# A decoder layer on eight cores: a new order of the first half, and pieces between scores and products

### What does this kernel compute?

```python
# x (16, 56, 256), ctx (16, 1500, 256), mask (16, 1500)
q, k, v = rope(x @ Wq + bq), rope(x @ Wk + bk), x @ Wv + bv    # 16 heads, 8 key/value heads
keep = topk(sigmoid(x @ Wr + br), 28)                          # per head, keys that stay
a = softmax(where(keep, q @ k.T / 4, -inf)) @ v
x = layernorm(x + a @ Wo + bo)
q2, k2, v2 = x @ Wq2.T + bq2, ctx @ Wk2.T + bk2, ctx @ Wv2.T + bv2
p = softmax(clip(where(mask, clip(q2 @ k2.T / 4, -50, 50), -1e4), -50, 50))
delta = norm(rs * ((p @ v2) @ Wo2.T + bo2)) * g + b
x = layernorm(x + delta)
h = silu(quantized(rmsnorm(x)) @ ternary(Wup).T)               # 256 -> 1024
x = layernorm(x + x + (h @ ternary(Wdown).T) * gamma)
```

### Which lines change?

The value weights of the self-attention travel with the constants in one transfer, and that product stands right behind the routing, ahead of the context pieces; ScalarE takes both its copies. There are 5 warming products at the start instead of 14, and twice 2 instead of 6 later. The bias of queries and keys is added first. The masks, the parts of the pieces and the low parts are reordered. The first high copy goes to GpSimd and the third to ScalarE. 13 pieces stand before the cycles instead of 16, in a new order of keys and values; the magnitudes of the up weights go into cycles 0 to 3. In each cycle the pieces stand between the scores and the products.

```diff
-BEFORE = 16
-LATE = (2, 1, 1, 2, 2, 1, 1, 2, 2, 2, 2, 2)
-DOWN_MAGNITUDES = (0, 1, 1, 2)
-LOWS = {3: 0, 4: 3, 5: 7}
-SUMS_AT = 3
-TERNARY_AT = (4, 5, 5, 6, 6, 9, 9, 10)
+BEFORE = 13
+LATE = (2, 2, 2, 2, 2, 2, 2, 2, 2, 2, 2, 1)
+UP_MAGNITUDES = (0, 1, 2, 3)
+DOWN_MAGNITUDES = (0, 1, 2, 2)
+LOWS = {4: 1, 5: 3}
+SUMS_AT = 4
+TERNARY_AT = (5, 6, 6, 8, 9, 9, 10, 10)
...
-WARM_FIRST, WARM_LOAD, WARM_OUT, WARM_NORM = 14, 6, 3, 23
+WARM_FIRST, WARM_TURN, WARM_OUT, WARM_NORM = 5, 2, 3, 23
...
-        VALUES = range(2, PIECES)
-        ORDER = [(n, r) for n in range(CHUNKS) for r in ((*VALUES, 0, 1) if n < 2 else (0, 1, *VALUES))]
+        ORDER = [(0, 2), (0, 3), (0, 4), (0, 5), (0, 0), (0, 1), (1, 2), (1, 3), (1, 0), (1, 1), (2, 0), (1, 4), (1, 5),
+                 (2, 1), (2, 2), (3, 0), (2, 3), (3, 1), (2, 4), (4, 0), (2, 5), (4, 1), (3, 2), (5, 0), (3, 3),
+                 (5, 1), (3, 4), (3, 5), (4, 2), (4, 3), (4, 4), (4, 5), (5, 2), (5, 3), (5, 4), (5, 5)]
...
-            sp.dma_start(wv1[:, :, :], w_v1).then_inc(wv1_in, 16)
...
+                te.wait_ge(set_ones, 1)
+                te.wait_ge(brow_in, 16)
+                te.matmul(S[2][:, 0:384], ones[0:1, :], brow[0:1, 0:384], start=True, stop=False)
                 te.wait_ge(first_in, 16)
                 for k in range(KD):
-                    te.matmul(S[2][:, 0:384], xTt[:, k, :], w1[:, k, :], start=k == 0, stop=False)
-                te.wait_ge(set_ones, 1)
-                te.wait_ge(brow_in, 16)
-                te.matmul(S[2][:, 0:384], ones[0:1, :], brow[0:1, 0:384], start=False, stop=True).then_inc(qk_ready, 1)
+                    mm = te.matmul(S[2][:, 0:384], xTt[:, k, :], w1[:, k, :], start=False, stop=k == KD - 1)
+                mm.then_inc(qk_ready, 1)
...
             queries_keys()
             route()
-            keep_warm(S[0], WARM_LOAD)
+            self_values()
+            keep_warm(A[1], WARM_TURN)
+            turn_queries_keys()
+            keep_warm(A[1], WARM_TURN)
+            self_scores()
             parts(0, 2, (0,))
-            turn_queries_keys()
             parts(2, 4, (0,))
+            masks()
             parts(0, 4, (1,))
-            self_scores()
-            parts(0, 2, (2,))
-            parts(4, 6, (0,))
-            parts(2, 4, (2,))
-            masks()
-            parts(4, 6, (1, 2))
-            parts(6, 8, range(3))
-            self_values()
+            parts(0, 4, (2,))
+            parts(4, 6, range(2))
             turn_exponentials()
-            parts(8, 10, range(2))
+            parts(4, 6, (2,))
             self_products()
             turn_reciprocals()
-            parts(8, 10, (2,))
+            parts(6, 8, range(2))
+            pieces(8, 9)
+            self_project()
+            pieces(9, 10)
+            parts(6, 8, (2,))
             pieces(10, 11)
-            self_project()
-            pieces(11, 14)
             turn_rows()
-            pieces(14, 15)
+            pieces(11, 12)
             cross_queries()
-            pieces(15, BEFORE)
+            pieces(12, BEFORE)
             for c in range(CYCLES):
                 scores(c)
+                pieces(*between(c))
                 if c > 0:
                     weigh(2 * c - 2)
                     weigh(2 * c - 1)
-                pieces(*between(c))
...
+            for j in range(2):
+                self_values(j)
+            se.wait_ge(qT_ready, 1)
+            se.copy(qT[:, :, :].rearrange("p j n -> p (j n)"), S[0][:, 0:256]).then_inc(qT_copied, 1)
             split_weights(0)
...
             for c in range(CYCLES):
                 exponentials(2 * c)
                 exponentials(2 * c + 1)
                 take_pieces(*between(c))
+                for part in steps_at(c, UP_MAGNITUDES):
+                    magnitudes(part)
...
             ge.wait_ge(chi0_ready[1], 1)
+            ge.wait_ge(clo0_ready[0], 1)
             ge.tensor_tensor(clo[:, 0, 1, :, :], c0_raw[1], chi[:, 0, 1, :, :].bitcast(F32), ALU.subtract)\
               .then_inc(clo0_ready[1], 1)
             weights_low(1)
+            split_high(1)
...
             route(0)
-            ve.wait_ge(chi0_ready[0], 1)
-            ve.tensor_tensor(clo[:, 0, 0, :, :], c0_raw[0], chi[:, 0, 0, :, :].bitcast(F32), ALU.subtract)\
-              .then_inc(clo0_ready[0], 1)
             ve.wait_ge(kT_ready, 1)
...
             for part in range(1, 6):
                 route(part)
-            split_low(1)
+            ve.wait_ge(chi0_ready[0], 1)
+            ve.tensor_tensor(clo[:, 0, 0, :, :], c0_raw[0], chi[:, 0, 0, :, :].bitcast(F32), ALU.subtract)\
+              .then_inc(clo0_ready[0], 1)
...
             ve.tensor_copy(st_wide[:, :].rearrange("p (h d) -> p h d", d=HD), spread(st_rec[:, :], 2, HD)).then_inc(p1_wide, 1)
-            split_low(2)
+            split_low(1)
...
             ve.tensor_tensor(rcos[:, 0:D], S[0][:, 0:D], recT[:, :], ALU.mult).then_inc(oT_copied, 1)
+            split_low(2)
...
             queries()
+            split_low(3)
...
-        "consts": np.concatenate([flat(w_r), consts], 1),
-        "w_v1": by_partition(a["L0_attn_Wv"]),
+        "consts": np.concatenate([flat(w_r), consts, flat(a["L0_attn_Wv"])], 1),
```

More of the change, by code:

```diff
@@ L53 @@
 HC = CH // 2
-BEFORE = 16
-LATE = (2, 1, 1, 2, 2, 1, 1, 2, 2, 2, 2, 2)
-DOWN_MAGNITUDES = (0, 1, 1, 2)
-FIRST_LATE = 3
-LOWS = {3: 0, 4: 3, 5: 7}
-SUMS_AT = 3
-TERNARY_AT = (4, 5, 5, 6, 6, 9, 9, 10)
+BEFORE = 13
[5 more added lines that the diff above has]
+TERNARY_AT = (5, 6, 6, 8, 9, 9, 10, 10)
 FINISH_AT = (7, 8)
-LATE_ROWS_AT = 3
-GAIN_AT = 8
-WARM_FIRST, WARM_LOAD, WARM_OUT, WARM_NORM = 14, 6, 3, 23
+LATE_ROWS_AT = 4
+GAIN_AT = 7
+WARM_FIRST, WARM_TURN, WARM_OUT, WARM_NORM = 5, 2, 3, 23
 SCALE = float(HD) ** -0.5
@@ L87 @@
 F_QK, F_ALL = KD * 128, KD * 512
+L_K, L_V = KD * 32, KD * 32 + K_ALL
+L_ALL = L_V + KD * 128
 H_ALL = KD * D + KD * HC
@@ L96, in spread, with build @@
     return ap.to_broadcast(shape)
-def build(nc, x, first, consts, values_0, ctx_0b, w_k, w_v1, ctx_in, mask, w_o, w_q2, w_o2, w_up, w_down,
+def build(nc, x, first, consts, values_0, ctx_0b, w_k, ctx_in, mask, w_o, w_q2, w_o2, w_up, w_down,
           rows_early, rows_late, out):
@@ L115, in build @@
         S4 = SC[:, 0:2, :, :].rearrange("p s a n -> p (s a) n")
-        consts_sb = sb("consts_sb", [128, KD * 32 + K_ALL])
-        w1r = consts_sb[:, 0:KD * 32].rearrange("p (k n) -> p k n", k=KD)
-        kc = consts_sb[:, KD * 32:KD * 32 + K_ALL]
+        consts_sb = sb("consts_sb", [128, L_ALL])
+        w1r = consts_sb[:, 0:L_K].rearrange("p (k n) -> p k n", k=KD)
+        kc = consts_sb[:, L_K:L_V]
+        wv1 = consts_sb[:, L_V:L_ALL].rearrange("p (k n) -> p k n", k=KD)
         ident = kc[:, K_ID:K_ID + 128]
@@ L171, in build @@
             wk_raw = early("wk_raw", [128, KD * D])
-            wv1 = early("wv1", [128, KD, 128])
             brow = early("brow", [1, R_BO1])
@@ L240, in build @@
         brow_in = sem("brow_in")
-        wv1_in = sem("wv1_in")
         wk_in = sem("wk_in")
@@ L285, in build @@
         sel_ready = sem("sel_ready")
-        vbd_ready = [sem(f"vbd_ready{j}") for j in range(2)]
+        vbd_ready = sem("vbd_ready")
         qT_ready = sem("qT_ready")
@@ L319, in build @@
         chi0_ready = [sem(f"chi0_ready{h}") for h in range(2)]
-        chi_ready = sem("chi_ready")
-        chi_late_ready = sem("chi_late_ready")
+        chi_ready = [sem(f"chi_ready{n}") for n in range(1, CHUNKS)]
         clo0_ready = [sem(f"clo0_ready{h}") for h in range(2)]
@@ L372, in chunk_in @@
             return c_in[(n - 1) % CR], 16 * ((n - 1) // CR) + 16
-        def high_made(n):
-            return (chi_ready, n) if n < FIRST_LATE else (chi_late_ready, n - FIRST_LATE + 1)
         def raw(n):
@@ L468, in route @@
                     for k in range(KD):
-                        mm = te.matmul(S[3][32 * b:32 * b + 32, 0:SLOT], w1r[:, k, :],
+                        mm = te.matmul(S[0][32 * b:32 * b + 32, 0:SLOT], w1r[:, k, :],
                                        xTt[:, k, SLOT * b:SLOT * b + SLOT], start=k == 0, stop=k == KD - 1)
@@ L473, in turn_queries_keys @@
             def turn_queries_keys():
+                te.wait_ge(er_ready, 1)
                 te.wait_ge(roped, 1)
@@ L478, in turn_queries_keys @@
                 mm.then_inc(qT_ready, 1)
-                te.transpose(S[1][:, 0:128], qkr[:, 256:384], ident).then_inc(kT_ready, 1)
+                te.transpose(S[2][:, 0:128], qkr[:, 256:384], ident).then_inc(kT_ready, 1)
             def self_scores():
@@ L485, in self_scores @@
                 te.wait_ge(kbd_ready, 1)
-                te.wait_ge(er_ready, 1)
+                te.wait_ge(vbd_ready, 2)
                 for j in range(2):
@@ L513, in self_values @@
             def self_values():
-                te.wait_ge(wv1_in, 16)
-                te.wait_ge(s1_sub, 2)
                 for b in range(B):
@@ L519, in self_values @@
                         for j in range(2):
```

(64 more changed lines are left out.)

### Where does the old version spend its time?

How to read it: one execution, slowest core, us unless ns; L and a number is a source line. 1 busy time by engine, 2 the same in 40 slices (tenths; PEclk the granted TensorE clock), 3 DMA queues, 4 the chain that set the end, 5 groups by cost and what they waited for, 6 DMA issues and landing times.

```text
span 103.0 us, 3696 instructions; the slowest of 8 cores (101.6 to 103.0 us)
## 1 busy us (share of the span) xinstructions
PE 92.2 (90%) x1623; PEld 71.1 (69%) x1623; DVE 66.1 (64%) x152; ACT 56.5 (55%) x98; POOL 19.3 (19%) x25
## 2 busy tenths in 40 slices
PE   5999959999999987999999999999799898997900
PEld 2344938869888886687998779998499774434800
DVE  5104997847154209965688799987938554777661
ACT  5003545737387857786876788687556920007400
POOL 7522970020014198000000000000000000260020
PEclk9999999999999999999999999999999999999997
DMA  2789999999971000000000000000000000000001
GB/s 64 211 188 290 303 307 291 356 299 329 272 240 50 0 0 0 6 10 0 6 6 0 6 0 6 6 0 6 0 6 0 6 0 0 0 0 6 0 0 45
DMA packets 3023, 8.54 MB, mean 83 GB/s; under 512 B 463, under 2 KB 1215, under 8 KB 2752
## 3 DMA queue, kind: packets, MB, share of 16 engines
q1 hardware_dynamic: 2936, 8.25, 26.4%
q10 hardware_dynamic: 72, 0.06, 0.2%
HBM read 8.20 MB, written 0.11 MB: 81 GB/s over the span
## 4 chain that ended last, share of the span: by engine, by line
PE 72%; issue 11%; ACT 6%; DVE 5%; POOL 2%; POOLq 1%; DVEq 0%; ACTq 0%
PE SC L619 15%; PE SC L655 13%; PE SC L624 11%; PE A L678 10%; PE SC L702 7%; ACT P L850 3%; PE A L624 3%; PE A L619 3%; POOL small L969 2%; ACT kst L812 1%; PE SC L459 1%; PE SC L522 1%; PE SC L578 1%; PE A L696 1%; PE SC L531 1%
## 5 line engine op out<-in xcount | busy, mean ns | idle before, releaser
L850 ACT ACTIVATE P<-SC,mbias,mscale 125x896 f32<-125x896 f32 (+1 forms) x25 | 25.3, 1066 | 8.6 <-PE SC L655 8.6
L1158 DVE TENSOR_SCALAR P<-P 125x896 f32<-125x896 f32 (+1 forms) x25 | 16.3, 658 | 11.3 <-ACT P L850 11.1
L655 PE MATMUL SC<-qbd,kst 32*125 32x112 f32 x384 | 13.7, 279 | 1.7 <-ACT kst L812 0.8
L655 PEld LDWEIGHTS SC<-qbd,kst 32*125 32x125 f32 x384 | 11.6, 183 | 4.5 <-ACT P L850 1.6
L702 PE MATMUL SC<-warm_w 128*128 128x512 bf16 x46 | 13.2, 447 | 1.1 <-DVE warm_w L1038 1.1
L969 POOL TENSOR_TENSOR small<-small,neg_half 128x1 f32<-128x1 f32 x4 | 2.2, 553 | 55.2 <-DVE small L1219 47.5
L678 PE MATMUL A<-P,v 125*32 125x56 f32 x768 | 12.2, 214 | 0.3 <-ACT v L815 0.3
L678 PEld LDWEIGHTS A<-P,v 125*32 125x32 f32 x768 | 10.4, 110 | 1.6 <-issue 0.4
L702 PEld LDWEIGHTS SC<-warm_w 128*128 128x128 bf16 x46 | 5.0, 112 | 7.8 <-issue 3.3
L812 ACT ACTIVATE kst<-SC,consts_sb 128x500 f32<-128x500 f32 x10 | 6.8, 675 | 3.6 <-PE SC L619 3.5
L624 PE MATMUL SC<-wv_hi,chi 128*125 128x256 f32 x36 | 7.8, 307 | 0.0
(11 more groups left out here) (196 smaller groups left out, 150.0 us busy)
## 6 DMA issues: line engine op xcount, KB each, us to landing
craw<-in_ctx_in SPq DMA_DIRECT2D x5, 500.0 KB, 10.4
up_raw<-in_w_up SPq DMA_DIRECT2D x1, 1024.0 KB, 13.8
down_raw<-in_w_down SPq DMA_DIRECT2D x1, 1024.0 KB, 16.5
rl<-in_rows_late SPq DMA_DIRECT2D x1, 640.0 KB, 12.9
first_sb<-in_first SPq DMA_DIRECT2D x1, 512.0 KB, 3.7
wo<-in_w_o SPq DMA_DIRECT2D x2, 256.0 KB, 11.5
half<-in_values SPq DMA_DIRECT2D x1, 506.0 KB, 7.4
wk_raw<-in_w_k SPq DMA_DIRECT2D x1, 256.0 KB, 8.7
```

Of the source, the lines that this page charges most:

```text
L655: mm = te.matmul(S[rg][0:CT, n:n + PAIR], kst[b][rows_g, r, CT * (i + h):CT * (i + h) + CT], qbd[rows_g, b, r, :, :], start=h == r == 0, s ...
L850: se.activation(o[:, g, :], S4[0:CT, g, n:n + HQ], ACT.Exp, bias=mbias[:, t:t + 1], scale=mscale[:, t:t + 1]).then_inc(p2_exp, 1)
L1158: ve.tensor_scalar(part, part, EXP_MAX, EXP_MIN, ALU.min, ALU.max).then_inc(p2_clip, 1)
```

### How long did it take before?

| what | value |
|---|---|
| measured, median of 3 runs | 105.03 us (104.91 to 105.17) |
| profiled execution | 104.79 us, span 103.0 us |
| TensorE busy | 92.2 us (90% of the span) |
| VectorE, ScalarE, GpSimd busy | 66.1, 56.5, 19.3 us |
| chain that ended last | TensorE 72%, ScalarE 6%, VectorE 5% |
| first scores of the context start | 36.40 us |
| scores of one cycle, products of one cycle (chain, 47.27 and 48.34 us) | 1.07 us, 0.93 us |
| two pieces of values (chain, 49.26 us) | 1.61 us |
| granted TensorE clock, 0 to 95 us | 1.00 |
| DMA share, 10 to 30 us | 0.95 to 0.99 |

### What did the forecast say?

TensorE was taken to bound the kernel almost throughout. Terms -1.9 - 0.5 + 0.4 - 0.5 - 0.7 gave -3.2 us at best, less 0.4 us for new waits: 102.2 us, range 100.2 to 104.3 us.

### Faster or slower?

Slower: a run takes 2.4% more time than it did.

The changed kernel takes 107.65 us (median, 107.44 to 107.81) beside 105.1 us (104.91 to 105.36) of the kernel before: 1.024 times as long, 95% interval 1.0207 to 1.0273. It is slower; the forecast was 102.2 us.

A forecast was written before the change was run, and what follows sets the result against it.

The forecast's parts named there:

- early stage: Start of the kernel: fewer warming products let queries and self-attention values run early; -1.9 - 0.5 + 0.4 us.
- the 0.4 us allowed for new waits: First half: 0.4 us taken off the gain for new short waits, VectorE's mask and GpSimd's low parts standing in a row.
- TensorE sets the end almost throughout: Whole kernel: TensorE is 90% busy in the profile and 72% of the chain of waits.
- the query product did start earlier: Start: with 5 warming products and the bias ahead of the data, the query and key product starts about 2 us sooner.
- the self-attention values: First half: this work, 1.9 us of a full TensorE, moves into early time before context data can be used; 1.9 us gained.
- The 0.9 us wait ahead of the self-attention's scores: First half: perhaps 0.5 us of this 0.9 us wait for the first scores goes too.
- The 0.4 us for a later start of the pieces: Start: the constants' transfer doubles, 128 KB come ahead of the context, so pieces start an estimated 0.4 us later.
- The cycles: Cycles after the first scores: moved pieces, neutral as work, fill waits; about 0.5 us in cycle 0 and 0.7 us before cycle 10.
- the two waits that were named: Cycle 0's wait for 2.10 us of exponentials with only 1.6 us of pieces; a 0.69 us keys eviction wait before cycle 10.
- The slack that was expected for the clamps: Cycles: putting pieces ahead of the products gives VectorE's clamps more slack; no size given.
- The last cycle ... should stay: Last cycle: limited by exponentials and clamps, so its time should not change.
- The named way to the slower side: First half: few warming products keep TensorE slow, pieces start about 3 us later; 105.8 us; chance of slower 0.11.

### Why was the prediction wrong?

The main cause of the measured 107.65 us is a count that no longer fits the order of the work. ScalarE's copy of a context piece (a block of projected keys or values) waits for the number of pieces done, by its place in the list; the new list of TensorE ends the two key pieces 8 and 9 before the value pieces 6 and 7, so the copies of the keys waited for pieces that end later. ScalarE idled for 3.49 us and TensorE then for 2.28 us. With only those four counts set to the real order the kernel took 104.38 us (102.85 to 104.95) instead of 107.65 us, below the 105.1 us of the kernel before. With 14 warming products in place of 5 on both sides, where executions agree closely, the same four counts took it from 106.42 to 103.46 us, 2.96 us. The prediction had nothing of this: its steps that failed are the whole gain of the early stage and the 0.4 us allowed for new waits.

Point by point:

- "TensorE sets the end almost throughout" held: the chain of the changed kernel is 66% TensorE (72% before).
- The early stage was to give 2.0 us net (1.9 + 0.5 - 0.4). It gave none; this step failed twice. First, the query product did start earlier, but by 1.1 and not 2 us (5.59 instead of 6.66 us, since its own data landed at 5.55 us on the slowest core), and at half the rate, 2.92 against 1.45 us, since TensorE stayed at the low level of its two; with 14 warming products put back the kernel took 106.42 us, 1.2 us less, although that product then started 2.3 us later. With the counts repaired as well, the warming was worth between 0.1 and 0.9 us (to 103.46 us, from a median of 104.38 us of executions that spread from 102.85 to 104.95 us). Second, the self-attention values did not move into free time. With both repairs (14 warming products and the four counts), work of 2.93 us had left the stretch from the first piece to the first scores, and the first piece of the slowest core started 3.14 us later, at 13.53 instead of 10.39 us. Before the change only some 1.2 us of warming (9.23 to 10.39 us) lay between the routing and the first piece; as long as the warming at the start stays, that was the room there was. The 0.9 us wait ahead of the self-attention's scores did go, but a wait of 0.60 us for the masks came in its place. The 0.4 us for a later start of the pieces through the larger transfer did not show: in the trace with both repairs TensorE waits for no data from the end of the warming to the first piece.
- "I take off 0.4 us for new short waits in the first half" is the term that failed most. The waits were sought between VectorE's mask and GpSimd's low parts (one of 0.6 us is there); the copies' counts in ScalarE's list were not held against the order in which TensorE ends the pieces. From the projection of the self-attention to the first scores it is 10.02 us in the slowest core of the changed kernel and 8.27 us with both repairs, so the late count costs 1.75 us there in waiting. On four other cores, where the granted clock fell to 0.50 after the hole, the same stretch took 11.12 to 11.24 us, 2.85 to 2.97 us more than the 8.27 us. With 14 warming products such cores are the slowest ones: the stretch is 11.14 us with the old counts and 8.27 us with the repaired ones, 2.87 of the 2.96 us between the two kernels. With 5 warming products the counts gave 3.3 us by the medians, and part of that is chance: the slowest core's first piece started at 14.50 us in the one trace and at 15.81 us in the other, which the counts do not touch.
- The cycles were to give 1.2 us (0.5 + 0.7). The direction was right and the size too small. From the first to the last scores it is 43.85 instead of 41.94 us, 1.91 us more, with four more pieces in it (one of keys and three of values, 1.55 + 3 x 0.71 = 3.68 us in the chain of the changed kernel), so about 1.8 us of waits went. By the steps from scores to scores, 0.6 us of it went in cycle 0 and 0.8 us ahead of cycle 10, the two waits that were named, and 0.3 us in cycle 1, where a keys piece had taken 1.82 instead of 1.55 us. The placement of the pieces ahead of the products kept another 1.0 us from being lost: with that undone alone the kernel took 108.64 us, as the products of one cycle then wait for a clamp that takes 2.98 us beside a fill of GpSimd. The slack that was expected for the clamps is therefore real, in one cycle.
- "The last cycle ... should stay": it became 0.4 us shorter, from the last scores to the end 24.25 instead of 24.66 us, with one piece of values fewer in it.
- The named way to the slower side, a TensorE that stays at the slow level with few warming products, did occur; it was given 105.8 us, and a slower kernel a chance of 0.11. It is real but the smaller part (1.2 us of the 4.2 us that both repairs bring back). Alone, with the counts repaired, it left the kernel at 104.38 us, not slower than before. That the kernel came out slower is thus no proof of that way.

With both repairs the kernel takes 103.46 us, 0.985 times the time before. The rest to the forecast of 102.2 us is 1.3 us. The first half was counted at a net gain of 1.6 us (2.0 - 0.4) and loses 0.2 us (the first scores start 2.95 us sooner, with 3.16 us of pieces taken out ahead of them); the cycles and the end together give 1.7 us (3.16 us of pieces taken in for 1.91 - 0.41 us) instead of 1.2 us; 1.8 - 0.5 = 1.3 us.

The Trainium skill, in "TensorE: Matmul & The Clock Gate", section "What's actually happening", says that the array's clock is at half rate when it has been idle and at full rate after sustained work, and that the watching does not restart with the kernel, so that the moment of the rise varies. This case's traces agree: the same five warming products (2.3 us on every core) were followed by full-rate work from about 9.3 us on one core and about 18 us on another.

### What carries over to other kernels?

Where a semaphore counts finished items and the waits are computed from an item's place in a list, a new order in the producer's list must be followed by new counts: go through each wait and ask which item brings the count there. Here two of the four counts were too large, which cost the time, and two were too small (the copies of pieces 6 and 7 waited for 7 and 8 pieces, where the real order asks for 9 and 10). The small ones did no harm only because ScalarE copies pieces 8 and 9 first, and a trace shows no idle time for them. Cutting the warming is no gain if the work then starts earlier at half the rate, and cores that leave the low level at different times make the slowest core slower: with 5 warming products the first piece of the eight cores started between 12.71 and 15.81 us, with 14 between 12.12 and 13.64 us. Before work is moved "into idle time", measure the gap between its two neighbours on the engine, since other warming products or a transfer can hide that there is none. A filler between two steps (here pieces ahead of products) can also hide a slow step of another engine (1.0 us here).

### What did the runs show of the hardware?

- A hole of about 2.3 us in TensorE's work near 30 us was followed on four of eight cores by 3 to 4 us at a granted clock of 0.50, and on the other four by none; with 14 warming products it was five of eight. With the hole at 0.55 us no core's clock fell there, in either of the two kernels that have it so. What sets apart the cores where it fell stays open. The windows of another core of the changed kernel (core 6), with the granted clock as the third number from the end:
```profile
30.00:31.00 1.00, 0.00 (x0) 0.00 (x0) 0.17 (x3) 1.00 (x2) 0.00 (x0) 1.00 1.01 270
31.00:32.00 1.00, 0.33 (x1) 0.33 (x2) 0.00 (x0) 0.89 (x3) 0.00 (x0) 0.83 1.03 352
32.00:33.00 1.00, 1.00 (x3) 0.83 (x3) 0.00 (x0) 0.00 (x0) 0.00 (x0) 0.50 0.78 308
```
- At the start the granted clock of the changed kernel is shown as 1.00 (5 to 8 us, slowest core) although the matmuls take twice their later time (2.92 against 1.45 us for the same four). There the durations, not the clock column, tell the level.
- In the kernel with the pieces of each cycle behind the products, one clamp of VectorE took 2.98 us beside a GpSimd fill of 2.66 us, against 0.63 us alone, and ended 0.5 us after the fill. The Trainium skill, in "SBUF — State Buffer", section "Who interferes with whom", says that VectorE in one of its two-port modes and GpSimd contend for a shared pair of ports, that this pair is an exclusive lock, and that whoever issues first has it for the whole instruction while the other is blocked. The times of the trace agree: the fill started at 40.08 us, the clamp at 40.26 us. In which mode the clamp ran no run shows.
